# VectorE's order within the steps of an LSTM with an RNN behind it: the gates' sums first, the RNN's work split up

**Trace summary.** One profiled execution on the slowest core, in us unless ns is written; L12 is line 12 of the kernel. 1 busy time (PEld: TensorE's weight loads), 2 busy tenths in 40 slices (PEclk: granted clock), 3 DMA queues, 4 the chain that ended last, 5 costly groups with the idle time before them and its releaser, 6 DMA issues.

```text
span 1753.6 us, 70861 instructions
## 1 busy us (share of the span) xinstructions
PE 1664.9 (95%) x32336; PEld 1624.5 (93%) x32336; DVE 1406.8 (80%) x2952; ACT 861.9 (49%) x2116; POOL 20.0 (1%) x42
## 2 busy tenths in 40 slices
PE   4899999999999999999999999999999999999997
PEld 3788899999999999999999999999999999999996
DVE  7877787888788888778888788888778788878877
ACT  3544444545444545444555445555454455454453
POOL 0000000000000000000000000000000000000000
PEclk9999999999999999999999999999999999999999
DMA  6102100000000000000000000000000000000000
GB/s 248 56 14 74 38 15 26 27 26 27 8 21 26 27 26 27 3 27 27 26 27 27 3 27 27 27 26 23 7 27 27 26 27 15 15 27 27 14 15 26
DMA packets 17261, 52.92 MB, mean 30 GB/s; under 512 B 1472, under 2 KB 1600, under 8 KB 16960
## 3 DMA queue, kind: packets, MB, share of 16 engines
q1 hardware_dynamic: 16816, 48.25, 7.6%
q10 hardware_dynamic: 144, 0.13, 0.0%
HBM read 31.60 MB, written 16.78 MB: 28 GB/s over the span
## 4 chain that ended last, share of the span: by engine, by line
DVE 64%; ACT 19%; issue 10%; PE 6%; DMA 0%; DVEq 0%; POOL 0%; ACTq 0%; POOLq 0%
DVE z_ig L831 5%; DVE z_fo L831 5%; DVE z_fo L828 5%; DVE z_ig L828 5%; ACT y_hi L615 3%; DVE rnn_z L828 3%; DVE h_scaled L902 3%; DVE cell L895 3%; DVE z_fo L893 3%; ACT tanh_cell L603 3%; ACT z_ig L578 3%; ACT z_fo L591 3%; DVE h_parts L907 3%; DVE arena L957 2%; DVE arena L912 2%
## 5 line engine op out<-in xcount | busy, mean ns | idle before, releaser
L1079 PE MATMUL ps_ig<-h_parts,wh_hi 128*128 128x128 f16 x3072 | 357.3, 220 | 20.0 <-DVE xz_even L823 6.7
L1079 PE MATMUL ps_fo<-h_parts,wh_hi 128*128 128x128 f16 x3072 | 354.6, 220 | 0.2 <-DVE wh_lo L702 0.2
L1080 PE MATMUL ps_ig<-h_parts,wh_lo 128*128 128x64 f16 x3072 | 352.7, 193 | 0.0
L1080 PE MATMUL ps_fo<-h_parts,wh_lo 128*128 128x64 f16 x3072 | 351.1, 193 | 0.0
L1079 PEld LDWEIGHTS ps_ig<-h_parts,wh_hi 128*128 128x128 f16 x3072 | 287.3, 98 | 25.6 <-DVE xz_even L823 8.8
L1079 PEld LDWEIGHTS ps_fo<-h_parts,wh_hi 128*128 128x128 f16 x3072 | 287.7, 98 | 0.4 <-DVE wh_lo L702 0.4
L1080 PEld LDWEIGHTS ps_ig<-h_parts,wh_lo 128*128 128x128 f16 x3072 | 274.2, 98 | 0.0
L1080 PEld LDWEIGHTS ps_fo<-h_parts,wh_lo 128*128 128x128 f16 x3072 | 273.7, 98 | 0.0
L1083 PE MATMUL ps_ig<-h_parts,wh_hi 128*128 128x128 f16 x1024 | 225.7, 220 | 0.0
L1083 PE MATMUL ps_fo<-h_parts,wh_hi 128*128 128x128 f16 x1024 | 225.3, 220 | 0.0
L536 ACT ACTIVATE rnn_z<-rnn_z 128x256 f32<-128x256 f32 x128 | 53.4, 417 | 302.5 <-DVE rnn_z L831 302.5
(11 more groups left out here) (164 smaller groups left out, 5616.7 us busy)
## 6 DMA issues: line engine op xcount, KB each, us to landing
xT<-in_x SPq DMA_DIRECT2D x32, 512.0 KB, 3.5
out<-arena SPq DMA_DIRECT2D x32, 512.0 KB, 2.8
arena<-in_Wx SPq DMA_DIRECT2D x5, 1024.0 KB, 8.6
arena<-in_Wh SPq DMA_DIRECT2D x5, 1024.0 KB, 14.0
spare<-in_Wx SPq DMA_DIRECT2D x8, 512.0 KB, 5.5
spare<-in_h ACTq DMA_DIRECT2D x1, 128.0 KB, 4.2
bias<-in_biases SPq DMA_DIRECT2D x1, 10.0 KB, 11.7
```

What stands on the lines that cost most here:

```text
L1079: nc.tensor.matmul(whole, hi, both, start=(k == 0), stop=False)
L1080: nc.tensor.matmul(first, lo, upper, start=False, stop=False)
```

**Timings so far.**

- time, median of 3 runs: 1754.47 us (1753.9 to 1755.25)
- profiled execution: its own time, span: 1755.39 us, 1753.6 us
- TensorE busy, granted clock: 1664.9 us (95%), 0.998
- VectorE busy, ScalarE busy: 1406.8 us (80%), 861.9 us (49%)
- chain that ended last: VectorE 64%, ScalarE 19%, issue 10%, TensorE 6%
- 320 to 900 us: TensorE busy 565.50 of 580, VectorE 468.42
- 900 to 1321 us: TensorE busy 410.81 of 421, VectorE 339.85
- 1321 to 1690 us: TensorE busy 360.52 of 369, VectorE 296.82
- the RNN's two sums (L828, L831), mean of one, 900 to 1321 us: 477 and 484 ns

**Reference program.**

```python
def lstm_step(carry, xz_t):                 # xz = x @ Wx + b for all steps
    prev_h, prev_c = carry
    z = xz_t + prev_h @ Wh                  # 64 x 2048
    ai, af, ao, ag = jnp.split(z, 4, axis=1)
    next_c = sigmoid(af) * prev_c + sigmoid(ai) * tanh(ag)
    next_h = sigmoid(ao) * jnp.tanh(next_c)
    return ((next_h, next_c), next_h)

def rnn_step(h_prev, xw_t):                 # xw = x @ Wx + b for all steps
    h_next = jnp.tanh(xw_t + h_prev @ Wh)
    return (h_next, h_next)

x = x + lstm(x, cond_1024, L0_cond_Wx, L0_cond_Wh, L0_cond_b)
x = x + rnn(x, cond_1024, L1_cond_Wx, L1_cond_Wh, L1_cond_b)
```

**Patch.** At the start of a step VectorE now does what belongs to the block's input products (`sum_c12`, in step 3 also the first `sum_c22`, in step 0 the lower parts of the next `x`) and then the LSTM's sum for `z_ig`, where it did a whole RNN step first. The RNN step is cut into four: `rnn_sum` stands behind `z_ig`'s sum, `rnn_upper` behind `z_fo`'s, `rnn_lower` behind the new cell, and `rnn_out` at the step's end. ScalarE's tanh for the RNN moves behind the gates' sigmoid and tanh. The maximum and the scales of `x` move from steps 1 and 2 to the ends of steps 0 and 1. The last block keeps its old order.

```diff
@@ ScalarE
-                    if k.rnn_before if s == 0 else k.rnn:
+                    rnn_step = k.rnn_before if s == 0 else k.rnn
+                    if rnn_step and k.last:
                         rnn_tanh(k.early_rnn_step(s))
...
                         nc.scalar.activation(gate_i, z_ig[:, 0:C, :], ACT.Sigmoid)
                         nc.scalar.activation(gate_g, z_ig[:, C:2 * C, :], ACT.Tanh).then_inc(ig_ready, 1)
+                    if rnn_step and not k.last:
+                        rnn_tanh(k.early_rnn_step(s))
@@ VectorE, lstm_step
+                rnn_step = (k.rnn_before if s == 0 else k.rnn) and not k.last
+                r = k.early_rnn_step(s)
+                if k.summed_before and s == 0:
+                    sum_c12(k.b, 1)
+                if summed and s == 3:
+                    sum_c12(k.b + 1, 0)
+                    sum_c22(k, 0)
+                if operands:
+                    lo_of_second_rows(k.b + 1)
+                    lo_of_first_rows(k.b + 1)
...
                              z_lo_ready, 2 * t + 1, z_ig_ready)
                 if k.first:
                     second_layer_piece(s, 0)
-                if operands:
-                    lo_of_second_rows(k.b + 1)
-                if summed and s == 3:
-                    sum_c22(k, 0)
+                if rnn_step:
+                    if s == 1:
+
+                        dve.wait_ge(proj_read, k.rnn_chunk(C))
+                    rnn_sum(r, first=k.rnn_first and s == 1)
                 dve.wait_ge(ig_ready, t + 1)
...
                              z_lo_ready, 2 * t + 2, z_fo_ready)
                 if k.first:
                     second_layer_piece(s, 1)
+                if rnn_step:
+                    rnn_upper(r)
...
                 nc.vector.tensor_tensor(cell[:, :, :], gate_f, gate_i, ALU.add).then_inc(cell_ready, 1)
                 if middle:
-                    rnn_state(r)
-                if operands:
-                    lo_of_first_rows(k.b + 1)
+                    rnn_upper(r)
+                if middle or rnn_step:
+                    rnn_lower(r)
                 dve.wait_ge(o_ready, t + 1)
...
                     y1_parts[k.parity][0][:, :, here], ALU.mult, ALU.subtract).then_inc(y_lo_ready, 1)
+                if rnn_step:
+                    rnn_out(r)
                 if operands and k.summed:
                     lo_of_sums(k.b + 1)
@@ VectorE, the blocks
-                    if k.rnn_before if s == 0 else k.rnn:
-                        early_rnn_step(k, s)
+                    if k.last:
+                        early_rnn_step_of_last(k, s)
...
-                        if s == 1:
+                        if s == 0:
 
                             dve.wait_ge(x_all_maxed, k.b + 2)
                             max_of_x(k.b + 2)
-                        if s == 2:
+                        if s == 1:
                             scales_of_block(k.b + 2)
                             unscale_of_x(k.b + 2)
```

More of the change, by code:

```diff
@@ L942, in rnn_sum, with rnn_upper @@
                              rxz[:, :, q * N:(q + 1) * N], rnn_z_lo_ready, r + 1, rnn_z_ready)
-            def rnn_state(r):
+            def rnn_upper(r):
                 dve.wait_ge(rnn_tanh_ready, r + 1)
@@ L948, in rnn_state, with rnn_lower @@
                                         ALU.mult).then_inc(rnn_hi_ready, 1)
+            def rnn_lower(r):
                 dve.wait_ge(rnn_hi_ready, r + 1)
@@ L957, in rnn_out, with early_rnn_step_of_last @@
                 nc.vector.tensor_tensor(here, here, rnn_z[:, :, :], ALU.add).then_inc(out_summed, 1)
-            def early_rnn_step(k, s):
+            def early_rnn_step_of_last(k, s):
                 r = k.early_rnn_step(s)
-                if s > 1 and k.last and 2 * (s - 1) >= BT:
+                if s > 1 and 2 * (s - 1) >= BT:
                     dve.wait_ge(last_proj_read, 2 * (s - 1) - BT + 1)
@@ L965, in early_rnn_step @@
                     dve.wait_ge(proj_read, k.rnn_chunk(C))
[L966 to L971, removed]
+                rnn_sum(r)
+                rnn_upper(r)
+                rnn_lower(r)
                 rnn_out(r)
```

**Predicted.** TensorE was taken as the bound, with only its waits to win: 28 x 1.27 = 35.6 us off 1754.5 gives 1719 us, plus a microsecond for small waits: 1720 us, range 1709 to 1741.

**After the run.** Faster: a run takes 3.0% less time than it did.

The changed kernel takes 1702.76 us (median of 4 runs, 1701.8 to 1703.4) against 1754.43 us before: a ratio of 0.9703, 95% interval 0.9691 to 0.9715. That is 51.7 us less, beyond the fast end of the range.

A forecast was written before the change was run, and what follows sets the result against it.

The forecast's parts named there:

- the size of a wait: TensorE's idle time in eight blocks, 10.2 us or 1.27 us a block, was taken as all that could be won.
- Blocks 1 and 2: Early blocks, which have other waits than the steady ones; the prediction left them out of its sum.
- The 28 blocks: Blocks with this scheme, in each of which both waits would go: 28 x 1.27 = 35.6 us.
- The microsecond: Added to the forecast time, 1719 us, for small TensorE waits that stay.
- TensorE is the wall.: From 900 to 1321 us TensorE is busy 410.81 of 421 us, so it was taken as the bound, despite VectorE's 64% chain.
- The sum for `z_ig` starts when its products end: In step 2, VectorE's `z_ig` sum, put first, can start some 1.4 us earlier.
- the 0.2 us of overrun: In step 2, the RNN's two sums (0.477 + 0.484 us) fill VectorE's idle 0.79 us and overrun it by about 0.2.
- both of TensorE's waits: Waits for ScalarE's reads in step 2 (3.2 + 3.2 us) and VectorE's last input sum (1.9 + 1.9), eight blocks, both go.
- The way to a slower time: RNN parts about 1.5 us late for TensorE's step 2 products: about 1760 us; slower had a chance of 0.05.

**Why the direction was forecast right, and the gain too small.**

The forecast was 1720 us, within 1709 to 1741; the kernel took 1702.76 us.

**The main cause.** A block gained 1.62 us (52.82 to 51.20 us between the stores of two blocks) because VectorE's list became shorter than TensorE's. Before, VectorE did each RNN step in one piece at the front of a step and waited for ScalarE there and behind every gate, 71 us in eight blocks by the sum of its waits for ScalarE in the trace; it never waited for TensorE. After, the RNN's pieces stand in those waits, which fall to 34 us, and VectorE waits another 28.3 us for TensorE's products: 3.5 us a block to spare. Without these 3.5 us its list takes 47.7 us a block, 5.1 less than the 52.82 before, and 4.6 of the 5.1 are waits for ScalarE (71 less 34 us in eight blocks). With the RNN's split alone the kernel took 1701.75 us, the time of the whole change (1702.76); with the other moves alone it took 1811.18 us against 1755.81 for the kernel before, measured beside it. So the split, with `z_ig`'s sum ahead of the RNN's pieces, is the whole gain, and the other moves by themselves cost 55 us, since they take work out of waits that nothing then fills.

**The step that failed: the size of a wait.** The prediction took TensorE's waits in eight blocks, 10.2 us of idle time, as all that could be won, 1.27 us a block or 35.6 us in 28 blocks, and held that no more could be won in a block. Each wait costs more than its idle time, because the row of a product lasts 0.22 us while the next product starts 0.06 us after it: the first 0.16 us of a stall pass as busy time. TensorE's timeline before, the products around one wait of each kind (the product behind the second, at 942.28, stands ahead of the prediction):

```profile
905.62 0.22 PE L1083 MATMUL ps_ig<-h_parts,wh_hi 128*128 128x128 f16 x1
906.32 0.23 PE L1079 MATMUL ps_ig<-h_parts,wh_hi 128*128 128x128 f16 x1 [0.47 <-DVE xz_even L823]
...
941.27 0.22 PE L1083 MATMUL ps_rnn<-rnn_parts,wh_hi 128*128 128x128 f16 x1
...
942.34 0.22 PE L1091 MATMUL ps_diff<-x_lo,wx_hi 128*128 128x128 f16 x1
```

Around a wait that shows as 0.79 us the starts lay 1.01 us apart, 0.95 more than between neighbours; around one of 0.47 us 0.70 us, 0.64 more. Together that is 1.59 us, where 1.26 was counted and 1.62 measured. With one of ScalarE's reads put later in the changed kernel, so that one wait came back, a wait that shows as 0.68 us lengthened the block by 0.86 us and the kernel by 24.7 us, against 19.1 us of idle time shown. TensorE's busy time says the same: 1664.9 us before and 1653.5 after for the same 32336 products, while the weight loads' stayed at 1624.5 and 1623.6. The Trainium skill, "Perfetto Trace Analysis", section "Identifying the Most-Contended Engine", calls the busy share of matmuls no good measure of how close a kernel is to its roofline, since they are pipelined, and names the share of peak FLOP/s and the busy share of LDWEIGHTS instead. The trace agrees that matmul busy time misleads: it changed by 11.4 us without a change in the products, that of the weight loads by 0.9 us. The Trainium skill, "Perfetto Trace Analysis", section "Tensor Engine Instruction (MATMUL, LD_WEIGHTS)", says that the end of a TensorE instruction is computed by the profiler and not observed. The 0.22 us rows whose neighbours start 0.06 us apart do not contradict that, and no run here can show it.

**What was left out.** Blocks 1 and 2 were set to nothing. They gave 9.3 us: between the same place of blocks 1 and 3 lay 116.97 us before and 107.64 us after. TensorE had waited there nine times for ScalarE's reads of the products, 8.0 us by the idle time shown and 9.4 us with 0.16 us more for each, and all but 0.2 us of that went too. The 28 blocks were one too many: the trace before shows 27 of each of the two waits, and none in block 30. The sum with these corrections is 27 x 1.62 + 9.3 = 53.0 us, against 53.7 us by the spans of the two profiled executions and 51.7 us by the medians of the times (the profiled execution before took 1755.39 us, longer than the other runs, and the one after 1701.8, less than the others). From one block's first new hidden state to the next one's, the 27 blocks together gained 44.8 us, as a few of them had taken up to 53.2 us before, and block 30 lost 0.6. The size of the waits alone would have moved the forecast to about 1712 us and blocks 1 and 2 alone to about 1711; it took both to pass 1709. The microsecond that the forecast added for small waits that stay was not needed: none stays between 320 and 1590 us.

**"TensorE is the wall."** This was half right. TensorE set how far the time could fall, but before the change VectorE's list set the time: 2.3 us a block of useless VectorE work made the kernel before 72.5 us slower (one run; some 9 us of this go with a lower clock of TensorE, as the last section shows), and left the changed kernel at 1702.66 us. The chain that ended last, 64% VectorE in the page before, had pointed to this; in the page after it is 91% TensorE.

**What held.** The sum for `z_ig` starts when its products end, in three steps of four; the RNN's sums fill the wait for ScalarE (2.36 us from `z_ig`'s first sum to the gates' product, against 2.32 us with the wait empty, less than the 0.2 us of overrun that was forecast); both of TensorE's waits went.

**The way to a slower time.** The forecast's way to about 1760 us was that the RNN's parts, formed only behind the new cell, would come too late for TensorE's RNN products. It did not come: TensorE does not wait for them in the steady blocks. Its 6.1 us of waits for them belong to the last block, whose order was kept.

**What to carry to other kernels.**

Where two engines are nearly full, ask which of them never waits for the other: in this kernel that one's list set the time, and its waits for a third engine were the place to put work. The gain ends at the other engine's own time, measured from start to start of its instructions across each wait; the rows of pipelined products hid 0.16 us of every wait here, so many short waits cost more than their idle time says. Moving work forward also empties the wait that it leaves; where nothing else filled that, the kernel became slower.

**What the runs showed of the hardware.**

TensorE's clock: in the kernel before with more VectorE work, TensorE waited about 3 us once a block, and after some of these waits the granted clock fell for a few microseconds. TensorE's timeline at such a wait, and the stretches behind it (length, busy us and products, granted clock, DMA share, GB/s):

```profile
975.13 0.22 PE L1089 MATMUL ps_rnn<-rnn_parts,wh_hi 128*128 128x128 f16 x1
978.19 0.23 PE L1097 MATMUL ps_diff<-x_hi,wx_hi 128*128 128x128 f16 x1 [2.85 <-ACT arena L446]
...
978.00:982.00 4.00, 3.81 (x44) 0.57 0.00 0
982.00:984.00 2.00, 2.00 (x52) 1.00 0.00 0
```

The mean of 0.57 is nearly all at 1.2 GHz, then 2.4 GHz again. Of the 27 such waits of that run, of 2.8 to 3.1 us, 14 were followed by such a fall (a mean of 0.72 to 0.74 in the 6 us behind the wait) and 13 were not (1.00). From the end of one wait to that of the next it is 55.70 to 55.85 us wherever the clock fell and 55.07 to 55.10 wherever it did not, so the longer blocks go with the falls one for one. With 12 longer blocks at about 0.74 us, that is some 9 us of the 72.5, and 28 x 2.3 = 64 us are the added work. In the kernel before, waits of 0.4 to 1.2 us between 110 and 1690 us left the clock at 1.00. Why only some of the long waits did this was not tried; their length does not tell them apart (2.84 and 3.05 us stand among both).

Dependent work on VectorE: an operation over 128x256 elements shows 0.42 us, and the next one starts 0.34 us after it began if it needs nothing from it, but 0.46 us after if it waits for its result. Three operations of VectorE's timeline after; the second needs the first, the third does not need the second (the 75 such triples from 330 to 1290 us have 0.45 to 0.46 and 0.34 to 0.35 us):

```profile
894.20 0.42 DVE L909 TENSOR_TENSOR z_fo<-z_fo,cell 128x256 f32<-128x256 f32 x1 [0.28 <-ACT z_fo L594]
894.66 0.42 DVE L911 TENSOR_TENSOR cell<-z_fo,z_ig 128x256 f32<-128x256 f32 x1
895.00 0.42 DVE L970 SCALAR_TENSOR_TENSOR rnn_parts<-rnn_z,rnn_parts 128x256 f16<-128x256 f32 x1
```

The RNN's halves, which before stood behind one another, now have other work between them. The Trainium skill, "VectorE: DVE Perf Modes", section "The DRAIN you can't avoid", says that eight chained copies took the same time with a semaphore after each as with one after the last. No run here repeats these copies; where an operation of this kernel waits for the one just ahead of it, the rows show 0.12 us more.
